# A transformer layer on one core: attention weights loaded as used, fewer filling matmuls, shorter norms

## The chip, the cores and the metric

The kernel runs on one core of one Trainium2 chip. The metric is the device time of one execution in microseconds (us). Five engines work side by side, each through its own list of instructions: TensorE (PE in the rows; PEld is its weight load), VectorE (DVE), ScalarE (ACT), GpSimd (POOL) and SyncE (SP), which only issues transfers here. They are ordered by semaphores alone, which the kernel's author sets by hand.

## The reference

x has 16 batches of 512 tokens of 128 features. The layer is attention, residual and layer norm, then a mixture of experts, residual and layer norm.

```
q1, q2 = [x, x_prev] @ W1_q.T, ... @ W2_q.T        # 16 heads of 4; x_prev is x shifted by one token
k1, k2 = x @ W1_k.T, x @ W2_k.T
q, k = lines(q1, q2), lines(k1, k2)                # six products p1[i]*p2[j] - p1[j]*p2[i],
                                                   # divided by their norm (at least 1e-12)
logits = q . (k @ J6.T) * 6**-0.5                  # J6 reverses the six and flips two signs
attn = softmax over the earlier tokens
y = (attn @ (x @ Wv.T + bv)) @ Wo.T + bo
x1 = layernorm(x + y)
out = layernorm(x1 + shared(x1) + two chosen of eight experts(x1))
```

## The kernel before

The first half works through the sixteen batches one by one. For each, TensorE transposes x (`transpose_x`), projects the points q1, q2, k1, k2 (`project_points`, lines 648 and 650) and the values (`project_values`). ScalarE copies them out. VectorE (`line_terms`) and GpSimd (`line_products`) multiply the six pairs, VectorE subtracts, squares, sums, takes the inverse norms (`inverse_norms`, lines 1264 to 1273) and writes the features (`write_features`, lines 1278 to 1289) in fp16 as a high and a low part. TensorE transposes the features in four groups of four heads (`transpose_feat`, line 672), VectorE copies each group (`copy_feat`, line 1293).

A group's scores are made in five pieces (`scores`, line 701), turned into exponentials by ScalarE (line 1046), masked on the diagonal blocks by GpSimd (`mask`, line 546) and used by TensorE to weigh the values (`weigh`, line 716). After four groups the result is transposed, divided by its sum (`normalise`), transposed again, projected (`project_out`), and VectorE adds the residual and takes mean and variance (`residual`, lines 1310 to 1320). GpSimd takes the inverse root, VectorE writes x1 and its fp16 halves, TensorE makes the router's logits, VectorE chooses two experts (`choose`, `slots`), and GpSimd scatters the rows to the experts' lists by indirect transfers (`dispatch`, line 254), two for each of four tiles. That starts with batch 3, and all these steps of earlier batches are laced into the four groups of the current one.

The order is written out in one function `body` for each engine. A `body` of batch b works on b's scores, on the projections and features of b + 1, on the output of b - 1, the router of b - 2 and the scatter of b - 3. Batches 0 to 3 and the last two stand by themselves, the rest are a loop of two. Some places matter here:

- TensorE makes fifteen times, between `logits(3, 0)` and the first feature transpose of b + 1, twelve filling matmuls whose result no one reads (`stay_busy`, line 683): eight after group 1 has been copied out of PSUM, four after the high part of the features is written. Then the transposes of group 0 wait for the features and for the router's logits to be read, those of group 1 for the residual to be read.
- TensorE's `weigh` of a group waits until all seven masks of that group are done. GpSimd does them in order, between scatters.
- VectorE does the whole of `residual` before the four `copy_feat`, then copies the next x (`copy_xT`, line 1243), then adds the output bias to x (`add_bias`, line 1389).
- ScalarE's `body` begins with `load_x`, which waits for that `add_bias`, and its first exponential stands behind it.

At the start, SyncE issues twelve loads of the attention's weights and biases, in the layout of the reference, and behind them nine of the experts' weights. ScalarE issues the x of batches 0 and 1. GpSimd writes constants: two identities, the first column of xT, two buffers of zeros, counters. TensorE waits for all nineteen constants and all twelve loads, then transposes five weight tiles (line 633), VectorE copies them (lines 1211 to 1222) with reversed order and changed signs of some columns in 24 small operations; the value bias is taken through Wo into the output bias (lines 758 and 1229), Wr is transposed and split (lines 759 to 1233). Only then comes `transpose_x` of batch 0.

The second half, the experts and the last norm, is not touched.

Of the kernel before, what the change touches and what calls it, by code (L numbers as in the profile page):

```python
# [12 lines left out]
FP32 = mybir.dt.float32  # L13
# [21 lines left out]
H_UP = 8.0  # L35
ROW = P + 2
# [33 lines left out]
def block_program(nc, x, W1_q, W2_q, W1_k, W2_k, Wv, bv, Wo, bo, Wr, rb, w_experts, out):  # L70
    NB = x.shape[0]
    ctx = ExitStack()
    with ctx:
# [25 lines left out]
        w_oT = sb("w_oT", [P, P])  # L99
# [13 lines left out]
        wr_raw = sb("wr_raw", [NE, P])  # L113
# [28 lines left out]
        def sb_a(name, shape, dt=FP32):  # L142
# [9 lines left out]
        nhalf = sb_a("nhalf", [P, NT * HH])  # L152
        rs_a = sb_a("rs_a", [P, NT * HH])
        rs_b = sb_a("rs_b", [P, NT * HH])
        w_nat = sb_a("w_nat", [P, 8, P])
        w_allT = sb_a("w_allT", [P, 3 * P])
        w_prevT = sb_a("w_prevT", [P, P])
        bv_col = sb_a("bv_col", [P, 1])
# [23 lines left out]
        wT_full = sem("wT_full"); wT_read = sem("wT_read")  # L182
# [3 lines left out]
        feat_hi = sem("feat_hi"); feat_done = sem("feat_done"); featT_full = sem("featT_full"); featT_read = sem("featT_read")  # L186
# [15 lines left out]
            (w_nat[0:64, 0, :], W1_q[:, 0:P]), (w_nat[64:128, 0, :], W1_k),  # L202
            (w_nat[0:64, 1, :], W2_q[:, 0:P]), (w_nat[64:128, 1, :], W2_k),
            (w_nat[:, 2, :], Wv), (w_nat[0:64, 3, :], W1_q[:, P:2 * P]), (w_nat[64:128, 3, :], W2_q[:, P:2 * P]),
            (w_nat[:, 4, :], Wo),
            (bv_col[:, :], bv.rearrange("(p o) -> p o", o=1)),
            (bo_bc[:, :], bo.partition_broadcast(P)), (wr_raw[:, :], Wr), (rb_bc[:, :], rb.partition_broadcast(P)),
# [268 lines left out]
        def _(pool):  # L476
# [29 lines left out]

            pool.memset(pad_rows[:, :, 0:P + 1], 0.0).then_inc(pad_done, 1)
# [20 lines left out]

            def line_products(c):

                pool.wait_ge(pts_read, 2 * (c + 1))
                pool.wait_ge(prodB_read, c)
                for dst, many, one in products(prodB, 0, 1):
                    pool.tensor_tensor(dst, many, one, ALU.mult).then_inc(prodB_done, 1)  # L534

            def inv_std(c):
                pool.wait_ge(var_done, c + 1)
                pool.tensor_tensor(rstd[:, :], vareps[:, :], minus_half[:, 0:NT], ALU.pow).then_inc(rstd_done, 1)

            def mask(b, g, chunks=range(NCHUNK)):  # L540
                for c in chunks:
                    pool.wait_ge(s_exp, NCHUNK * HP * b + NCHUNK * g + c + 1)
                    pool.sem_inc(parted, 1)
                    for first, step in SQUARES[c]:
                        v = probs[:, g % 2, c, :].rearrange("p (n k) -> p n k", k=P)[:, first::step, :]
                        pool.affine_select(out=v, in_=v, compare_op=ALU.is_ge, fill=0.0, base=0,  # L546
                                           pattern=[[0, v.shape[1]], [1, P]], channel_multiplier=-1).then_inc(masked, 1)
            line_products(0)
# [78 lines left out]
        def _(pe):  # L627
            pe.wait_ge(consts, CONSTS)
            pe.wait_ge(wts_in, 16 * len(loads))
            for j in range(5):  # L630
                if j >= 2:
                    pe.wait_ge(wT_read, j - 1)
                pe.transpose(W[j % 2][:, 0:P], w_nat[:, j, :], ident[:, :]).then_inc(wT_full, 1)
# [42 lines left out]
            def stay_busy(c, b, par, g, times):  # L676

                if c is None:
                    pe.wait_ge(o_read, HP * b + g - 1)
                else:  # L680
                    pe.wait_ge(feat_hi, c + 1)
# [981 lines left out]
```

## Time and profile before

| | us |
|---|---|
| median of 3 runs | 1081.52 |
| lowest and highest | 1076.04 and 1082.41 |
| the profiled execution | 1073.06 |
| its span, first to last instruction | 1071.3 |
| batch loop, first to last copy of x (line 1243) | 18.28 to 544.9 |
| mean granted clock of TensorE | 0.892 |

Times in the rows are microseconds from the start of the span. Busy times of TensorE are partly modelled: a matmul's recorded end is an estimate, its start is not. A row of the timeline gives start, duration, engine, line, operation, what it writes and reads, how many of it were merged (x4), and in brackets how long the engine had stood idle before it and what released it. The granted clock is a share of 2.4 GHz and has two levels here, 1.0 and 0.5 (1.2 GHz); a mean between them is a stretch with both.

### The profile page before, as it was taken

How to read it: one execution, taken by the hardware profiler on the slowest of the kernel's cores; microseconds unless marked ns; L12 is line 12 of the kernel's file. 1: busy time of each engine (PE TensorE's matmuls, PEld its weight loads, DVE VectorE, ACT ScalarE, POOL GpSimd, SP SyncE). 2: the span in 40 equal slices, each digit the busy share in tenths (PEclk: the TensorE clock that was granted, in tenths of full speed). 3: DMA queues.
4: the chain of work that ended last, by engine and by line, in shares of the span. 5: the costliest groups of instructions: out<-in, count | busy, mean ns of one | idle time of the engine just before them, and what ended most of it. 6: DMA issues, size and time to landing. Idle time of an engine off the chain costs nothing.

```text
span 1071.3 us, 25099 instructions
## 1 busy us (share of the span) xinstructions
PE 817.5 (76%) x7852; PEld 511.3 (48%) x7853; DVE 683.4 (64%) x1842; ACT 587.0 (55%) x907; POOL 628.8 (59%) x907
## 2 busy tenths in 40 slices
PE   3489998889989998998889677787787777677400
PEld 2234544445444444444444355676565656555300
DVE  2757688888786788778887556544444434444384
ACT  1367777777666677677767622334444443444336
POOL 5245567778786787778777644024444444444484
PEclk9779999999889999999999987988989888989655
DMA  4000001111110111011100404611313131312195
GB/s 172 11 1 11 21 21 50 37 31 35 39 44 15 49 39 39 20 49 39 39 21 31 139 26 124 160 46 44 95 44 101 39 95 39 95 38 81 31 274 175
DMA packets 88399, 66.04 MB, mean 62 GB/s; under 512 B 8540, under 2 KB 78950, under 8 KB 88336
## 3 DMA queue, kind: packets, MB, share of 16 engines
q1 hardware_dynamic: 62672, 39.77, 13.1%
q0 software_dynamic: 8768, 17.07, 4.8%
q10 hardware_dynamic: 16896, 8.39, 2.6%
q8 instruction: 36, 0.59, 0.2%
q14 instruction: 27, 0.22, 0.1%
HBM read 34.50 MB, written 31.74 MB: 62 GB/s over the span
## 4 chain that ended last, share of the span: by engine, by line
PE 53%; DVE 16%; issue 12%; ACT 8%; another core or an unknown queue 4%; POOL 2%; SPq 2%; DMA 2%; ACTq 1%; DVEq 0%; POOLq 0%
PE O L716 12%; PE S L896 11%; PE S L701 8%; PE O L912 5%; PE O L683 4%; PE W L672 3%; PE W L648 3%; DVE prodA L1249 2%; ACT hid L1160 2%; PE W L741 2%; ACT res L1188 2%; DVE hid L1563 2%; PE W L753 2%; ACT probs L1046 1%
## 5 line engine op out<-in xcount | busy, mean ns | idle before, releaser
L1046 ACT ACTIVATE probs<-S 128x1024 f32<-128x1024 f32 x320 | 323.3, 1035 | 135.6 <-PE S L701 86.3
L546 POOL TENSOR_SCALAR_AFFINE_SELECT probs<-probs 128x256 f32<-128x256 f32 (+1 forms) x448 | 233.8, 547 | 142.7 <-ACT probs L1046 141.0
L600 POOL DMA_INDIRECT z_scratch<-y,rows x144 | 141.4, 982 | 204.6 <-ACT y L1133 167.0
L1563 DVE TENSOR_TENSOR hid<-hid 128x512 f16<-128x512 f32 x104 | 72.0, 692 | 184.5 <-ACT hid L1160 160.1
L716 PE MATMUL O<-probs,v_aug 128*32 128x512 f32 (+3 forms) x2048 | 175.7, 463 | 8.1 <-POOL probs L546 8.1
L1141 ACT ACTIVATE silu<-S 128x512 f32<-128x512 f32 x104 | 62.2, 598 | 204.9 <-PE S L896 150.6
L701 PE MATMUL S<-qkT 32*128 32x512 f16 (+3 forms) x1024 | 138.1, 310 | 31.3 <-PE S L701 18.6
L254 POOL DMA_INDIRECT rows_scratch<-xrow,slot_i x128 | 131.1, 1025 | 44.8 <-issue 28.1
L912 PE MATMUL O<-w_T,hid 128*128 (+1 forms) x1248 | 106.1, 238 | 61.1 <-DVE hid L1563 54.8
L896 PE MATMUL S<-xT_rt,w_T 128*128 128x256 f16 x864 | 127.9, 303 | 20.8 <-issue 14.4
L912 PEld LDWEIGHTS O<-w_T,hid 128*128 128x128 f16 x1248 | 88.6, 107 | 81.6 <-issue 60.5
L896 PEld LDWEIGHTS S<-xT_rt,w_T 128*128 x864 | 88.5, 108 | 44.6 <-issue 27.5
L701 PEld LDWEIGHTS S<-qkT 32*128 32x128 f16 x1024 | 38.7, 92 | 128.2 <-issue 44.9
L716 PEld LDWEIGHTS O<-probs,v_aug 128*32 128x32 f32 x2048 | 55.1, 113 | 78.1 <-issue 57.0
L1160 ACT CAST hid<-hid 128x512 f16<-128x512 f32 x104 | 63.6, 612 | 19.2 <-DVE hid L1540 16.3
L1293 DVE COPY qkT<-W 128x1024 f16<-128x1024 f16 x64 | 43.2, 687 | 47.2 <-PE W L672 47.2
L1540 DVE SCALAR_TENSOR_TENSOR hid<-silu,S 128x512 f32<-128x512 f32 x104 | 70.7, 680 | 0.0
L1053 ACT COPY oT_raw<-O 128x512 f32<-128x512 f32 x64 | 37.4, 585 | 51.5 <-PE O L716 32.5
L1249 DVE TENSOR_TENSOR prodA<-p 128x192 f32<-128x192 f32 (+2 forms) x96 | 48.1, 586 | 25.4 <-ACT p L1031 25.4
L534 POOL TENSOR_TENSOR prodB<-p 128x192 f32<-128x192 f32 (+2 forms) x96 | 54.8, 605 | 14.2 <-ACT p L1031 13.7
L896 PE MATMUL S<-xT_sh,w_T 128*128 128x256 f16 x384 | 54.7, 295 | 10.5 <-DMA x_in<-x_scratch 5.3
L648 PE MATMUL W<-w_allT,xT 128*128 128x256 f32 x128 | 45.3, 438 | 8.7 <-DVE xT L1243 8.7
(158 smaller groups left out, 1219.3 us busy)
## 6 DMA issues: line engine op xcount, KB each, us to landing
rows<-rows_scratch SPq DMA_DIRECT2D x72, 130.0 KB, 2.6
z<-z_scratch SPq DMA_DIRECT2D x32, 256.0 KB, 4.3
x_in<-in_L_attn_x ACTq DMA_DIRECT2D x16, 256.0 KB, 2.8
x_scratch<-x SPq DMA_DIRECT2D x16, 256.0 KB, 2.3
x1T_scratch<-x1T SPq DMA_DIRECT2D x16, 256.0 KB, 2.0
xT_sh<-x1T_scratch SPq DMA_DIRECT2D x16, 256.0 KB, 5.0
x_in<-x_scratch SPq DMA_DIRECT2D x16, 256.0 KB, 5.3
out<-res ACTq DMA_DIRECT2D x16, 256.0 KB, 3.0
```

Of the source, the lines that this page charges most:

```text
L254: pool.indirect_dma_start(out=rows_dram, in_=xrow[:, par, t, k, :], in_offset=None, out_offset=bass.IndirectOffsetOnAxis(ap=slot_i[:, par, ...
L546: pool.affine_select(out=v, in_=v, compare_op=ALU.is_ge, fill=0.0, base=0, pattern=[[0, v.shape[1]], [1, P]], channel_multiplier=-1).then_ ...
L600: pool.indirect_dma_start(out=z_dram, in_=y[:, q, a, :], in_offset=None, out_offset=bass.IndirectOffsetOnAxis(ap=rows[:, q, a, P + 1:P + 2 ...
L648: pe.matmul(w[:, 2 * j * P:2 * (j + 1) * P], xT[:, 1 + t * P:1 + (t + 1) * P], w_allT[:, 0:2 * P], start=True, stop=False, skip_group_chec ...
L701: mm = pe.matmul(S[(g + c) % 2][:, col:col + T - kb * P], k, q, start=True, stop=True)
L716: mm = pe.matmul(O[g % 2][32 * j:32 * j + 32, kb * P:T], v_aug[:, par, kb, 4 * g + j, :], probs[:, g % 2, c, col:col + T - kb * P], start= ...
L896: mm = pe.matmul(S[r % 2][:, k * UNIT:(k + 1) * UNIT], weights(e, w, k), xT[:, a, :], start=(n == 0), stop=(n == 2))
L912: mm = pe.matmul(O[par][:, a * P:(a + 1) * P], hid16[:, par, h, k * UNIT + a * P:k * UNIT + (a + 1) * P], weights(e, w, 4 + k), start=(n = ...
L1046: act.activation(probs[:, g % 2, c, :], S[(g + c) % 2][:, :], ACT.Exp, scale=-SCALE / SPLIT_UP ** 2).then_inc(s_exp, 1)
L1160: act.copy(hid16[:, r % 2, 0, :], hid[:, r % 2, :]).then_inc(hi_done, 1)
L1540: dve.scalar_tensor_tensor(out=hid[:, par, :], in0=silu[:, par, :], scalar=H_UP / UP ** 2, in1=S[par][:, 2 * UNIT:4 * UNIT], op0=ALU.mult, ...
L1563: dve.tensor_tensor(hid16[:, par, 1, :], hid[:, par, :], hid16[:, par, 0, :], ALU.subtract)\
```

## The change

1. The attention's weights come in one array, transposed and with the key columns already reversed. It is loaded in two transfers: the four projections' tiles into `w_allT` (first in SyncE's list), and Wo, Wr and bv into `w_late`. Two small loads remain beside them. The five transposes, their copies and the transpose of Wr go; three sign changes on VectorE stay.
2. TensorE waits for four constants instead of nineteen and starts with x of batch 0. The bias product moves behind the first values. GpSimd's first `line_products` moves ahead of the pad rows and of the constants of the second half.
3. `stay_busy` is called once with four matmuls instead of twelve; the wait for the high part of the features goes.
4. `residual` is cut in two: the addition stays, the statistics (`variance`) move between the second and the third `copy_feat`. `add_bias` moves from behind `copy_xT` to between the third and the fourth `copy_feat`.
5. The inverse norms take nine operations instead of thirteen.

```
@@ TensorE
-            pe.wait_ge(consts, CONSTS)
-            pe.wait_ge(wts_in, 16 * len(loads))
-            for j in range(5):
-                if j >= 2:
-                    pe.wait_ge(wT_read, j - 1)
-                pe.transpose(W[j % 2][:, 0:P], w_nat[:, j, :], ident[:, :]).then_inc(wT_full, 1)
+            pe.wait_ge(consts, 4)
...
-            pe.wait_ge(wT_read, 5)
-            pe.wait_ge(bv_spread, 1)
-            pe.matmul(W1[:, 0:P], bv_cols[:, :], w_oT[:, :], start=True, stop=True).then_inc(wT_full, 1)
-            pe.transpose(W0[:, 0:NE], wr_raw[:, :], ident[0:NE, 0:NE]).then_inc(wT_full, 1)
-            pe.wait_ge(wT_read, 7)
             transpose_x(0, 0)
+            pe.wait_ge(signs_done, 3)
             project_points(0, 0)
             project_points(0, 1)
             project_values(0)
+            pe.wait_ge(bv_spread, 1)
+            pe.matmul(W1[:, 0:P], bv_cols[:, :], w_oT, start=True, stop=True).then_inc(bo_full, 1)
+            pe.wait_ge(consts, CONSTS)
+            pe.wait_ge(bo_read, 1)
...
-                    stay_busy(None, b, par, 2, 8)
-                    stay_busy(b + 1, b, par, 2, 4)
+                    stay_busy(b, par, 2, 4)
@@ SyncE
+            sp.dma_start(w_allT[:, :], w_attention[:, 0:4 * P]).then_inc(w_in, 16)
             for dst, src in loads:     # now w_late, bo_bc, rb_bc
@@ ScalarE
             copy_points(0, 1)
+            act.wait_ge(consts, CONSTS)
             copy_values(0, 0)
@@ VectorE, start
+            dve.wait_ge(w_in, 16)
+            both = w_allT[:, 0:2 * P].rearrange("p (j s h c) -> p j s h c", j=2, s=2, c=4)
+            for cols in (both[:, :, 0, :, 1], both[:, :, 1, :, 0],
+                         w_prevT.rearrange("p (s h c) -> p s h c", s=2, c=4)[:, :, :, 1]):
+                dve.tensor_scalar(cols, cols, -1.0, None, ALU.mult).then_inc(signs_done, 1)
+            def spread_bias():
+                dve.wait_ge(wts_in, 16 * len(loads))
+                dve.tensor_copy(bv_cols[:, :], spread(bv_col, 1, P)).then_inc(bv_spread, 1)
+            def small_constants():   # waits for consts; Wr's two halves, iota_e, rb4, then bo_bc after bo_full
...
             copy_xT(0)
+            spread_bias()
             line_terms(0)
+            small_constants()
             subtract_terms(0)
@@ VectorE, inverse norms
                 chain(dve.tensor_scalar(nrm[:, :], nrm[:, :], 1e-24, None, ALU.max))
-                dve.tensor_scalar(nhalf[:, :], nrm[:, :], -0.5, None, ALU.mult)
-                chain(dve.tensor_scalar(rs_b[:, :].bitcast(I32), nrm[:, :].bitcast(I32), 1, None,
-                                        ALU.logical_shift_right))
-                chain(dve.tensor_scalar(rs_a[:, :].bitcast(I32), rs_b[:, :].bitcast(I32), -1.0, float(0x5f3759df),
+                chain(dve.tensor_scalar(rs_a[:, :].bitcast(I32), nrm[:, :].bitcast(I32), -0.5, ROOT_SEED,
                                         ALU.mult, ALU.add))
-                for _ in range(3):       # three steps of three operations
+                error()                  # two operations
+                chain(dve.scalar_tensor_tensor(...))
+                error()
+                chain(dve.scalar_tensor_tensor(...))
+                chain(dve.scalar_tensor_tensor(...))
@@ VectorE, body
                     for g in range(HP):
                         copy_feat(b + 1, 1 - par, g)
                         lower_weights(b, g)
+                        if g == 1 and not first:
+                            variance(b - 1)
+                        if g == 2:
+                            add_bias(b + 1, 1 - par)
                 if ahead(b):
                     copy_xT(b + 2)
-                if not last:
-                    add_bias(b + 1, 1 - par)
```

## Rows read from the trace of the kernel before

**Rows 1.** The page: TensorE's granted clock, tenths of full, in 40 slices
```profile
PEclk9779999999889999999999987988989888989655
```

**Rows 2.** Timeline of the start: start, duration, engine, line, operation
```profile
0.79 0.99 ACTq L1071 DMA_DIRECT2D x_in<-in_L_attn_x  x2
...
9.87 0.33 POOL L505 MEMSET next_slot<- 128x1 f32 x8
...
11.87 0.66 PE L633 MATMUL W<-ident,w_nat 128*128 128x128 f32 x2 [11.87 <-DMA rb_bc<-in_L_ffn_rb]
...
16.45 0.29 DVE L1229 TENSOR_TENSOR bo_bc<-W,bo_bc 128x128 f32<-128x128 f32 x1 [0.95 <-PE W L758]
...
17.02 0.17 DVE L1237 COPY rb<-rb_bc 128x32 f32<-128x32 f32 x1
...
17.07 1.12 PE L638 MATMUL W<-ident,x_in 128*128 128x128 f32 x4 [0.46 <-DVE wr_T L1233]
...
19.03 1.22 PE L648 MATMUL W<-w_allT,xT 128*128 128x256 f32 x2 [0.84 <-DVE xT L1243]
...
25.22 3.40 POOL L534 TENSOR_TENSOR prodB<-p 128x192 f32<-128x192 f32 x6 [11.44 <-ACT p L1031]
...
28.72 0.96 DVE L1254 TENSOR_TENSOR prodA<-prodA,prodB 128x768 f32<-128x768 f32 x1 [0.60 <-POOL prodB L534]
```

**Rows 3.** Busy time by stretch, two batches: PE, PEld, DVE, ACT, POOL, clock, DMA
```profile
292.90:332.90 40.00, 36.06 (x319) 18.03 (x317) 28.68 (x82) 24.76 (x31) 28.09 (x43) 0.87 0.10 33
369.30:404.00 34.70, 31.49 (x320) 16.70 (x319) 28.62 (x83) 24.63 (x31) 27.74 (x43) 1.00 0.12 38
```

**Rows 4.** Timeline of TensorE, fillers in two batches and what follows them
```profile
321.50 4.45 PE L683 MATMUL O<-qkT,ident 128*128 128x512 f16 x12
...
394.25 2.76 PE L683 MATMUL O<-qkT,ident 128*128 128x512 f16 x12
396.85 0.61 PE L672 MATMUL W<-ident,feat 128*128 128x128 f16 x8
...
398.59 1.06 PE L716 MATMUL O<-probs,v_aug 128*32 128x512 f32 x8
```

**Rows 5.** Timeline of VectorE: features' last copy, feature groups' copies
```profile
395.01 0.25 DVE L1289 COPY feat<-feat 128x384 f16<-128x384 f16 x1
...
397.77 1.30 DVE L1293 COPY qkT<-W 128x1024 f16<-128x1024 f16 x2
400.25 0.69 DVE L1293 COPY qkT<-W 128x1024 f16<-128x1024 f16 x1 [1.18 <-PE W L672]
```

**Rows 6.** Timeline of GpSimd in the same batch: masks of group 2
```profile
391.27 3.35 POOL L546 TENSOR_SCALAR_AFFINE_SELECT probs<-probs 128x256 f32<-128x256 f32 x4
...
397.05 1.35 POOL L546 TENSOR_SCALAR_AFFINE_SELECT probs<-probs 128x256 f32<-128x256 f32 x3
```

**Rows 7.** Transfers of the first 45 us: count, KB each, us to landing
```profile
w_T<-in_w_experts SPq DMA_DIRECT2D x9, 384.0 KB, 7.9
x_in<-in_L_attn_x ACTq DMA_DIRECT2D x2, 256.0 KB, 3.3
```

**Rows 8.** Timeline of VectorE at the start: the inverse norms
```profile
31.96 0.23 DVE L1265 TENSOR_SCALAR nhalf<-nrm 128x128 f32<-128x128 f32 x1
...
32.35 0.23 DVE L1268 TENSOR_SCALAR rs_a<-rs_b 128x128 int32<-128x128 int32 x1
...
35.23 0.29 DVE L1273 SCALAR_TENSOR_TENSOR rs_a<-rs_b,rs_a 128x128 f32<-128x128 f32 x1
```

**Rows 9.** Line 683 alone: count, duration min/median/max in ns, first and last start
```profile
L683 PE MATMUL O<-qkT,ident x180: 379/379/634, 69.4 to 573.4; 128*128 128x512 f16 x180
```

**Rows 10.** Timeline of ScalarE: the first exponential of a batch
```profile
295.03 1.02 ACT L1046 ACTIVATE probs<-S 128x1024 f32<-128x1024 f32 x1 [2.10 <-DVE xres L1389]
```

**Rows 11.** Busy time by stretch, around the first feature transposes, columns as above
```profile
38.60:41.90 3.30, 2.91 (x27) 2.66 (x28) 1.67 (x5) 0.00 (x0) 0.00 (x0) 0.50 0.00 0
41.90:45.30 3.40, 2.15 (x18) 1.46 (x16) 2.53 (x4) 0.00 (x0) 0.00 (x0) 0.98 0.00 0
```

More of the change, by code:

```diff
@@ L505, in _, with line_products, inv_std, mask @@
                 pool.memset(next_slot[:, e:e + 1], float(e * CAP)).then_inc(consts, 1)
+            def line_products(c):
+                pool.wait_ge(pts_read, 2 * (c + 1))
+                pool.wait_ge(prodB_read, c)
+                for dst, many, one in products(prodB, 0, 1):
+                    pool.tensor_tensor(dst, many, one, ALU.mult).then_inc(prodB_done, 1)
+            def inv_std(c):
+                pool.wait_ge(var_done, c + 1)
+                pool.tensor_tensor(rstd[:, :], vareps[:, :], minus_half[:, 0:NT], ALU.pow).then_inc(rstd_done, 1)
+            def mask(b, g, chunks=range(NCHUNK)):
+                for c in chunks:
+                    pool.wait_ge(s_exp, NCHUNK * HP * b + NCHUNK * g + c + 1)
+                    pool.sem_inc(parted, 1)
+                    for first, step in SQUARES[c]:
+                        v = probs[:, g % 2, c, :].rearrange("p (n k) -> p n k", k=P)[:, first::step, :]
+                        pool.affine_select(out=v, in_=v, compare_op=ALU.is_ge, fill=0.0, base=0,
+                                           pattern=[[0, v.shape[1]], [1, P]], channel_multiplier=-1).then_inc(masked, 1)
+            line_products(0)
             pool.memset(pad_rows[:, :, 0:P + 1], 0.0).then_inc(pad_done, 1)
@@ L527, in _ @@
                 pool.memset(base8[:, e:e + 1], float(e * CAP - (UNIT - 1))).then_inc(consts2, 1)
[L529 to L548, printed above, removed]
             def last_batch(b):
@@ L1269, in inverse_norms, with error @@
                                         ALU.mult, ALU.add))
-                for _ in range(3):
+                def error():
                     chain(dve.tensor_tensor(rs_b[:, :], rs_a[:, :], rs_a[:, :], ALU.mult))
-                    chain(dve.tensor_tensor(rs_b[:, :], rs_b[:, :], nhalf[:, :], ALU.mult))
-                    chain(dve.scalar_tensor_tensor(out=rs_a[:, :], in0=rs_b[:, :], scalar=1.5, in1=rs_a[:, :],
-                                                   op0=ALU.add, op1=ALU.mult))
+                    chain(dve.tensor_tensor(rs_b[:, :], rs_b[:, :], nrm[:, :], ALU.mult))
@@ new lines, in inverse_norms @@
+                error()
+                chain(dve.scalar_tensor_tensor(out=rs_a[:, :], in0=rs_b[:, :], scalar=-ROOT_FIRST, in1=rs_a[:, :],
+                                               op0=ALU.add, op1=ALU.mult))
+                error()
+                chain(dve.scalar_tensor_tensor(out=rs_c[:, :], in0=rs_b[:, :], scalar=-10.0 / 3.0 * ROOT_GAIN ** 2,
+                                               in1=rs_b[:, :], op0=ALU.add, op1=ALU.mult))
+                chain(dve.scalar_tensor_tensor(out=rs_a[:, :], in0=rs_c[:, :], scalar=5.0 * ROOT_GAIN ** 4,
+                                               in1=rs_a[:, :], op0=ALU.add, op1=ALU.mult))
@@ L1311, in residual, with variance @@
                                   ALU.add).then_inc(y_read, 1)
+            def variance(c):
                 dve.wait_ge(y_read, c + 1)
@@ L1436, in body @@
                 if last:
+                    variance(NB - 2)
                     read_logits(NB - 3)
@@ L1572, in _ @@
             residual(NB - 1, 1)
+            variance(NB - 1)
             early(3)
```

101 lines of the change are left out of this document (42 added, 59 removed).

## The prediction

> **What bounds the kernel now.** I read the page first. The reader is to see in its row of granted clocks that TensorE runs near full clock in most slices of the span and low in the first [rows 1]. So two stretches are worth a closer look: the start, where nothing runs at full pace, and the attention loop, whose fifteen groups of filling matmuls the change cuts.
>
> The timeline of the start shows one chain. The x of batch 0 is asked for at 0.79, but TensorE's first instruction comes at 11.87 and is released by the landing of the last small load. Then come five weight transposes with their copies on VectorE, the bias product and the transpose of Wr. Only at 17.07 is x transposed, and at 19.03 projected [rows 2].
>
> In the loop I took one batch that ran wholly at full clock, 34.7 us from one copy of x to the next, and one that did not, 40.0 us at 0.87 [rows 3]. In the first, TensorE walks its list nearly without a gap: twelve fillers from 394.25, the first transposes of the next batch's features at 396.85, and the weighting of group 2 at 398.59 [rows 4]. The question is who arrives next if the fillers are gone. VectorE has the features ready at 395.26 [rows 5]. GpSimd finishes the masks of group 2 at 398.40, only 0.19 before TensorE weighs them [rows 6]. So this loop is bound by TensorE's order of work, with GpSimd two tenths of a microsecond behind it.
>
> **The start.** Before the first projection, five weight transposes, their copies, the bias product and the transpose of Wr go, and the wait for all loads becomes a wait for one. The x load (256 KB) lands 3.3 after its issue [rows 7], so at about 4.1. The identity is ready by then, since GpSimd writes it first of all the constants, which end at 10.20 [rows 2]. The weights' first transfer is also 256 KB and goes at 0.8, beside the two x loads. Its landing is not in the trace: 4.1 if it costs what x costs, 8.7 if it costs the 7.9 of an expert load of 384 KB [rows 7]. I take 5.0, near x, because no queue stands ahead of it as one does ahead of the experts. Transposed from 4.2, x would be projected 1.96 later, as before [rows 2], at 6.2. The weights and their three sign flips on VectorE, none of which should pass the 0.29 of the larger 128x128 addition [rows 2], fit before x's copy in that time. So 6.2 instead of 19.03: 12.8 earlier (9.1 if the weights land at 8.7, 13.0 if the clock helps). All constants, for which ScalarE now waits before the values and VectorE inside its own list, are done at 10.20, while GpSimd's line products move from 25.22 to 12.4, so this wait costs nothing; its margin is 2.2. GpSimd's pad rows and their two DMAs move behind those products, and the scatter that needs them is three batches away. VectorE's spreading of the bias waits for the three loads left; all twelve had landed at 11.87, before VectorE's products would begin. The nine expert loads move ahead with the queue, and no one waits for them here. The bias product moves behind the values on TensorE, which then has nothing to do until the features come.
>
> Five small operations now stand on VectorE between its products and the subtraction. Their like ran from 16.45 to 17.19; with the waits between them I count 0.9. VectorE stood 0.60 there anyway, waiting for GpSimd [rows 2], so they add 0.3. The last of them waits for the bias product, which TensorE ends while VectorE is still at its own products.
>
> The norms lose four of thirteen steps: the halving and the shift, 0.39 together, and two of the nine chained steps, which follow each other every 0.32 [rows 8]. That is 1.0 here, on the path. The start gains 12.8 - 0.3 + 1.0 = 13.5 (9.8 to 14.0).
>
> **Fillers.** 180 fillers [rows 9], twelve in each of 15 batches, become 60. At full clock one costs (396.85 - 394.25) / 12 = 0.217, so eight are 1.74 a batch; in the half-clock batch twelve take 4.45, so eight are 2.97 [rows 4]. What comes next:
> - The features. They land at 395.26, when four fillers end at 394.25 + 0.87 = 395.12. Alone, that would cap the gain. The norms' 1.0 brings them to 394.2, before the fillers' end, so this cap goes; the norms are worth nothing more in the loop than this.
> - The statistics. VectorE now takes the residual, copies two groups, does the statistics, copies the third, adds the bias, copies the fourth. Before, the first copy waits for the statistics until 397.77 [rows 5], though its transposes start at 396.85 and need 0.6. This wait goes. Residual and statistics together fill VectorE from 395.26 to 397.77; the statistics, the longer part, fall between the second copy and the third, where VectorE stood idle 1.18 for TensorE [rows 5]. I cost them at nothing. If that cover is short, the third copy is late by up to a microsecond, and TensorE needs nothing of it before the feature transposes end. GpSimd takes the variance only at the start of the next batch.
> - The bias addition. ScalarE stands 2.10 for it at the start of each batch [rows 10]. Moved ahead, it frees the first exponential, but the projected points come from TensorE, which does not wait for that; I count 0.3, bounds 0 and 2.1.
> - GpSimd's masks. TensorE would reach the weighting 1.74 earlier, but the masks have only 0.19 to give. They could come earlier: the four masks from 391.27 take 3.35 where three others take 1.35 [rows 6], because VectorE works on the features beside them, and that work moves forward by 1.0. Some of the excess of 3.35 - 4 x 0.45 = 1.55 may go; from 0 to 1.1, I take 0.6.
>
> So a batch of this kind gains 0.3 + 0.3 + 0.6 = 1.2 (0.2 to 2.0), with 0.3 the usual margin of the masks. Seven of the fifteen are such, with margins from 0.16 to 0.87. In the other eight (three before the scattering begins, five with a half-clock stretch) the masks are over 1.3 ahead; there I take 2.0 each (1.1 to 3.0). The loop: 7 x 1.2 + 8 x 2.0 = 24.4 (10 to 38).
>
> **The clock** is the one price the trace does not show. Fewer fillers mean that more of TensorE's work after them is feature transposes. In the stretch from 38.6 to 41.9 TensorE did only feature transposes at 0.50, and the next stretch was granted 0.98 [rows 11]: transposes raised it. So I take no loss; the bounds are none and the 5.3 that separate the two batches of [rows 3].
> The Trainium skill (TensorE: Matmul & The Clock Gate, Part 4: PE-mode transpose) says that a transpose doesn't count as busy for the clock gate as a matmul does; by that, the four fillers would be followed by work that lets the clock fall, which is the slower rival below, at 1120. Here the trace does not agree, by the 0.50 and 0.98 just named.
>
> **The sum.** The profiled execution took 1073.1, of which 1071.3 is its span. 1073.1 - 13.5 - 24.4 = 1035.2. That execution lies 8.5 under the median of the runs, 1081.5; I keep this distance and forecast 1043.
>
> **Rivals.**
> - *The masks decide.* If GpSimd gains nothing, the seven batches gain 0.2 to 0.9 and the others 1.4: 7 x 0.4 + 8 x 1.4 = 14. Then 1073.1 - 13.5 - 14 + 8.5 = 1054. For it: the margin of 0.19, and that masks and feature writes go on colliding, only elsewhere. Against: eight batches have room. 0.22.
> - *Everything counts.* If masks come as early as TensorE, and the norms' 1.0 shortens the path too, a batch gains 2.8 and the loop 42: 1026. For it: VectorE had stood in TensorE's way with its late copy. Against: the masks. 0.13.
> - *The clock pays it back in part,* and the loop gains nothing: 1073.1 - 13.5 + 8.5 = 1068. For it: five of the batches fall already. 0.06.
> - *Slower: the clock falls at the fillers.* The half-clock batch lost 5.3 for some 10 us at half (0.13 of its 40 us lost means 0.26 of them at half), 0.5 per microsecond. If each batch ran at half from its fillers to the copy of x, 394.3 to 404.0 [rows 3, 4], it would lose 5 more, 75 in all, against 38 won: 1081.5 + 37, about 1120. It decides from 5 us of half clock more in each batch. Against: [rows 11]. 0.04.
> The forecast itself has 0.55.
>
> **Numbers.** The range leaves out the slower rival and the clock's partial one, and takes in the other rivals and the bounds: 1024 to 1058. A change of 1%, 11 us, is about what a measurement of this kernel can tell from none. The start alone brings over that, so faster has the first three cases and a little of the clock's partial one, 0.91; the same has the rest of that, 0.05; slower 0.04.
>
> **What would show it.** TensorE's first projection near 6 instead of 19; the first features 13.5 earlier. In a full-clock batch: four fillers of 0.22, feature transposes straight behind them, and a new wait of TensorE at the weighting of group 2, ended by a mask, of some 0.5. If there is no such wait, the masks' term was too careful; if it is over 1.2, they decided. ScalarE's wait for the bias addition gone. A full-clock batch of 33.5 instead of 34.7. The forecast is wrong if half-clock stretches follow the fillers in most batches, or if the weights land after 9.

## The result, and the profile after

The changed kernel took **1044.7 us** (median of ten runs, 1038.2 to 1050.4) against 1075.3 before (ten runs, 1070.0 to 1088.4): a ratio of 0.971, interval 0.967 to 0.975. Its profiled execution took 1045.6, 27.4 less than the 1073.1 of before. Of these, 10.0 are the start (second copy of x at 33.9, before at 43.9), 16.5 the loop from there to the last copy of x (484.5, before 501.0), and 1 all the rest.

The start of the changed kernel, from its timeline (start, duration, engine, line, operation, tiles, count, idle time before and what ended it):

```profile
1.95 3.50 POOL L494 MEMSET feat<- 128x4096 f16 x1
...
4.45 4.56 DVE L1205 TENSOR_SCALAR w_allT<-w_allT 128x32 f32<-128x32 f32 x3 [4.45 <-DMA w_allT<-in_w_attention]
...
5.40 3.50 POOL L495 MEMSET v_aug<- 128x4096 f32 x1
...
5.41 1.08 PE L636 MATMUL W<-ident,x_in 128*128 128x128 f32 x4 [5.41 <-DMA x_in<-in_L_attn_x]
...
6.53 2.48 DVE L1225 COPY xT<-W 128x512 f32<-128x512 f32 x1
...
9.19 1.19 PE L646 MATMUL W<-w_allT,xT 128*128 128x256 f32 x2 [2.69 <-DVE xT L1225]
...
27.91 0.25 DVE L1274 COPY feat<-feat 128x384 f16<-128x384 f16 x1
```

The weights landed at 4.45, sooner than the 5.0 I took, and the projection began at 9.19 instead of 19.03 [rows 2], but not at 6.2. Two things are late. The x of batch 0 is there at 5.41, not at 4.1. And three sign flips of 32 columns needed 4.56, the copy of x behind them in VectorE's list 2.48: both end at 9.01, just after GpSimd's second large zero fill (8.90). That fill stood in the kernel before too, where no one waited for VectorE then. The features end at 28.16, 10.7 sooner than before.

A batch of the loop that runs at full clock, its TensorE, GpSimd and VectorE in the timeline:

```profile
234.37 0.79 POOL L527 TENSOR_SCALAR_AFFINE_SELECT probs<-probs 128x256 f32<-128x256 f32 x2
235.38 1.55 POOL L527 TENSOR_SCALAR_AFFINE_SELECT probs<-probs 128x256 f32<-128x256 f32 x2 [0.22 <-ACT probs L1040]
...
237.31 0.25 DVE L1274 COPY feat<-feat 128x384 f16<-128x384 f16 x1
...
237.40 1.04 PE L678 MATMUL O<-qkT,ident 128*128 128x512 f16 x4
238.28 0.61 PE L670 MATMUL W<-ident,feat 128*128 128x128 f16 x8
...
239.36 1.36 POOL L527 TENSOR_SCALAR_AFFINE_SELECT probs<-probs 128x256 f32<-128x256 f32 x3
...
240.78 1.06 PE L711 MATMUL O<-probs,v_aug 128*32 128x512 f32 x8 [0.69 <-POOL probs L527]
```

These rows answer to [rows 4 to 6]. Four fillers, feature transposes straight behind them, and then the foreseen wait: TensorE stands 0.69 at the weighting of group 2 until the last mask. In the stretches between two copies of x (busy time of PE, PEld, DVE, ACT and POOL, then granted clock) one sees what remained and what went:

```profile
135.94:174.41 38.47, 32.97 (x311) 17.56 (x309) 30.42 (x81) 26.52 (x32) 26.69 (x44) 0.91 0.11 35
174.41:212.44 38.03, 34.27 (x311) 17.91 (x309) 28.27 (x79) 25.28 (x30) 25.83 (x42) 0.87 0.12 36
212.44:246.18 33.74, 29.77 (x311) 15.88 (x309) 28.41 (x78) 24.79 (x31) 26.89 (x43) 1.00 0.13 41
246.18:280.37 34.19, 29.92 (x311) 15.90 (x311) 28.88 (x79) 25.14 (x31) 27.14 (x43) 1.00 0.12 39
```

Two batches took 38, near the two slowest of before (37.7 and 40.1); from 212 on every batch is at full clock, 33.74 and 34.19 in turn but for one of 34.74. Before, full-clock batches took 34.66 and 35.2 in turn, and half-clock stretches came in all parts of the loop: 44.4 us of it between the second and the last copy of x, now 34.6 (summed from the records of the granted clock).

### The profile page after: what moved, and what is told of

It is laid out like the page before. It is cut to its first block, busy times and chain, and to the rows that moved or that the text cites. A ratio compares the mean times of both kernels' runs of the same rounds, so it can differ in the third digit from the quotient of the medians.

```text
span 1043.8 us, 24732 instructions
## 1 busy us (share of the span) xinstructions
PE 782.3 (75%) x7726; PEld 494.9 (47%) x7727; DVE 675.9 (65%) x1755; ACT 589.3 (56%) x907; POOL 619.8 (59%) x907
## 3 DMA queue, kind: packets, MB, share of 16 engines
q1 hardware_dynamic: 62032, 39.77, 13.5%
## 4 chain that ended last, share of the span: by engine, by line
PE 47%; issue 15%; DVE 14%; ACT 9%; another core or an unknown queue 5%; POOL 4%; DMA 2%; SPq 1%; ACTq 1%; DVEq 0%; POOLq 0%
PE O L711 13%; PE S L890 10%; PE S L696 7%; PE O L906 5%; PE W L646 4%; ACT probs L1040 3%; ACT hid L1155 2%; PE W L670 2%; PE W L736 2%; POOL probs L527 2%; PE W L648 2%; DVE hid L1556 2%; DVE hid L1533 1%; ACT res L1183 1%
## 5 line engine op out<-in xcount | busy, mean ns | idle before, releaser
L711 PE MATMUL O<-probs,v_aug 128*32 128x512 f32 (+3 forms) x2048 | 172.9, 457 | 16.2 <-POOL probs L527 16.2
L256 POOL DMA_INDIRECT rows_scratch<-xrow,slot_i x128 | 128.5, 1004 | 45.0 <-issue 27.7
L890 PE MATMUL S<-xT_rt,w_T 128*128 128x256 f16 x864 | 125.7, 301 | 24.0 <-issue 17.0
L1047 ACT COPY oT_raw<-O 128x512 f32<-128x512 f32 x64 | 37.4, 585 | 48.3 <-PE O L711 29.0
```

Of the source, the lines that this page charges most:

```text
L256: pool.indirect_dma_start(out=rows_dram, in_=xrow[:, par, t, k, :], in_offset=None, out_offset=bass.IndirectOffsetOnAxis(ap=slot_i[:, par, ...
L711: mm = pe.matmul(O[g % 2][32 * j:32 * j + 32, kb * P:T], v_aug[:, par, kb, 4 * g + j, :], probs[:, g % 2, c, col:col + T - kb * P], start= ...
L890: mm = pe.matmul(S[r % 2][:, k * UNIT:(k + 1) * UNIT], weights(e, w, k), xT[:, a, :], start=(n == 0), stop=(n == 2))
```

## The experiments

Three groups, each on one chip. All numbers of the table but the time are from one profiled execution each, so a small difference in half clock can be that of the execution; the time is a median: of 10 runs for p1, p2, p3 and p13, of 4 for the others. "Full" are full-clock batches in the later loop, odd and even (the loop body holds two). The experts' stretch is from the first transposed row to TensorE's last instruction; no variant touches its code.

| kernel | time | second copy of x | loop | half clock in it | full, odd / even | experts |
|---|---|---|---|---|---|---|
| before | 1075.3 | 43.9 | 501.0 | 44.4 | 34.66 / 35.2 | 314.6 |
| changed | 1044.7 | 33.9 | 484.5 | 34.6 | 33.75 / 34.19 | 316.1 |
| p1 twelve fillers | 1068.2 | 33.9 | 506.7 | 48.3 | 34.70 / 35.13 | 313.6 |
| p2 masks first | 1070.8 | 33.1 | 516.8 | 91.8 | none | 310.4 |
| p3 thirteen-step norms | 1076.5 | 35.2 | 513.1 | 65.0 | 34.57 / none | 310.8 |
| p4 small zero fills | 1040.4 | 32.0 | 482.1 | 30.7 | 33.75 / 34.18 | 310.1 |
| p5 old places | 1030.8 | 33.7 | 479.3 | 27.3 | 33.67 / 34.5 | 305.9 |
| p6 no fillers | 1042.2 | 33.5 | 489.9 | 54.6 | 33.73 / 34.5 | 304.8 |
| p9 start alone | 1071.5 | 34.5 | 512.7 | 61.4 | 34.60 / none | 305.0 |
| p10 eight fillers | 1038.0 | 33.9 | 488.6 | 34.6 | 34.11 / 34.5 | 305.7 |
| p14 changed again | 1039.1 | 33.5 | 484.3 | 27.3 | 33.73 / 34.4 | 304.9 |
| p12 old places, small fills | 1033.6 | 31.4 | 483.0 | 37.1 | 33.65 / 34.5 | 305.0 |
| p11 scatters apart | 1068.5 | 33.7 | 516.0 | 99.2 | none | 303.4 |
| p13 p11 and p12 | 1049.3 | 31.7 | 497.4 | 78.4 | none / 33.50 | 304.6 |

The kernel before had medians of 1074.4, 1074.5 and 1061.5 in the three groups; in the last two its runs spread from 1055 to 1084 and from 1051 to 1082, so there I compare variants with each other. The experts' stretch takes 303 to 306 us in these two groups, in the changed kernel too, against 310 to 316 elsewhere: that goes with the group of runs, each on its chip, and not with the variant.

**p1 and p3: one half of the loop's change undone.**

```
-                    stay_busy(b, par, 2, 4)
+                    stay_busy(b, par, 2, 12)
```

> The changed kernel with twelve fillers again, in one group behind the copy of group 1; all else as changed. Masks theory: TensorE now waits 0.69 at the weighting of group 2 for GpSimd's masks, so of the eight fillers' 1.74 that much hides in the wait; a full-clock batch goes from 34.0 to 35.0 (mean of two neighbours) and the total from 1045 up by 13 to 17, to about 1060, and the wait at the weighting is gone. Rival 1, the fillers' whole time counts: 35.7 a batch, total about 1071. Rival 2, the gain came from elsewhere (statistics, bias addition): a batch stays at 34.0, total 1045.

p3 has the old inverse norms, thirteen steps and three rounds, in the changed kernel:

```
-                error()
...
+                for _ in range(3):
+                    chain(dve.tensor_tensor(rs_b[:, :], rs_a[:, :], rs_a[:, :], ALU.mult))
+                    chain(dve.tensor_tensor(rs_b[:, :], rs_b[:, :], rs_c[:, :], ALU.mult))
+                    chain(dve.scalar_tensor_tensor(out=rs_a[:, :], in0=rs_b[:, :], scalar=1.5, in1=rs_a[:, :],
+                                                   op0=ALU.add, op1=ALU.mult))
```

> The changed kernel with the thirteen-step norms of before. Masks theory: the features land 1.0 to 1.3 later in a batch, TensorE's first feature transpose comes 0.4 to 0.8 later, and most of that is taken from the 0.69 that it waits for masks; the start is 1.0 longer; a batch 34.0 to 34.3, total 1045 to 1050. Rival, the norms lie on the loop's path: 1.0 a batch, 35.0, total about 1061.

p1 measured 1068.2 (ratio to before 0.994, 0.990 to 0.999), p3 1076.5 (1.003, 0.999 to 1.006). Twelve fillers cost 0.95 in an odd full-clock batch and old norms 0.82; undoing either gives back nearly all that both together win over before (0.91). So only the later of two chains counts, and neither cut is worth anything alone. In p1 the later chain is TensorE's own list, and its wait for the masks is gone. In p3 it is GpSimd's: GpSimd and TensorE in the odd batch that starts at 213.68.

```profile
241.43 1.35 POOL L527 TENSOR_SCALAR_AFFINE_SELECT probs<-probs 128x256 f32<-128x256 f32 x3
...
242.84 1.06 PE L711 MATMUL O<-probs,v_aug 128*32 128x512 f32 x8 [1.22 <-POOL probs L527]
```

The last mask of group 2 ends 29.10 into this batch, in the changed kernel 28.28: 0.82 later, the whole loss, and the wait of 0.69 has become 1.22. So the norms pay in the loop by bringing the masks forward, a term of the prediction, and not by the features' landing, where it counted 0.14 for them (395.26 against 395.12). The expectation for p3, 34.0 to 34.3, took the masks to stay where they were and missed.

In p1, 14 batches at 0.95 make 13 of the 22.2 that its loop lost; 13.7 us more at half clock go with the rest. In p3, 14 batches at 0.82 make 11 of 28.6. Where the rest went shows in its even batches, 42.45 and 38.10 where the changed kernel has 34.19:

```profile
213.68:248.24 34.56, 29.96 (x311) 15.79 (x309) 29.04 (x82) 25.01 (x31) 27.81 (x43) 1.00 0.13 40
248.24:290.69 42.45, 35.82 (x311) 18.84 (x311) 28.35 (x82) 25.45 (x31) 26.36 (x43) 0.84 0.10 32
290.69:325.27 34.58, 29.96 (x311) 15.80 (x309) 29.06 (x82) 25.02 (x31) 27.86 (x43) 1.00 0.12 38
325.27:363.37 38.10, 31.60 (x311) 17.05 (x309) 28.35 (x83) 25.17 (x31) 25.97 (x43) 0.96 0.11 35
```

In the timeline of the batch of 42.45, VectorE and TensorE:

```profile
252.23 0.18 DVE L1336 TENSOR_SCALAR rt_prob<-rt_prob 128x32 f32<-128x32 f32 x1 [3.29 <-issue]
254.43 0.18 DVE L1341 TENSOR_REDUCE rmax<-rt_prob 128x4 f32<-128x32 f32 x1 [2.02 <-issue]
...
258.56 0.19 PE L798 MATMUL W<-picks,tri 128*128 128x32 f16 x1 [2.51 <-DVE picks L1346]
```

VectorE stands 3.29 and then 2.02 with no wait that the profile shows, right behind the copy of x in the first batch of a loop pass; TensorE then stands 2.51 for VectorE's picks, and stretches of half clock follow, 3.4 to 17 us in such a batch. This repeats in all four even batches of the later loop (42.45, 38.10, 42.96, 38.35): together 25 us more than four of 34.2. p9, with the same norms, has the like (1.6 and 2.3 at 247 and 250), the kernel before has not. A line of p3's DMA queues, from 260 to 500, suggests why:

```profile
q14 instruction: 15, 0.12, 0.2%
```

In this stretch of the loop p3 and p9 move 15 packets each on the queue that carries instructions, all other kernels none while their loops run; in the batch of 42.45 one packet falls into each of VectorE's two idle times. So the body with four more steps on VectorE seems to fetch part of its instructions anew in each pass, and VectorE to wait for them. That is read from two traces and was not tested; the 25 us are then no price of the norms' arithmetic.

**p2: masks first.** GpSimd's last two masks of group 2 go ahead of the scatter of tile 2, to take away the 0.69.

```
                     if g == 2:
+                        mask(b, 2, (3, 4))
                         if sends(b):
                             dispatch(pool, b - 3, 1 - par, (2,))
-                        mask(b, 2, (3, 4))
```

> The changed kernel, but GpSimd makes the last two pieces' masks of group 2 before it scatters tile 2, not after. Masks theory: they come 2.2 earlier, TensorE's wait of 0.69 at the weighting goes, a full-clock batch falls from 34.0 to 33.3 and the total by 8 to 10, to about 1036. Rival, something else is just as late (the exponentials of that group, VectorE's copies, or the masks of group 3): the wait moves there, a batch stays at 34.0 and the total at 1045.

It took 1070.8 (ratio to before 0.996, 0.992 to 0.999), a clear miss. Timeline of GpSimd, TensorE, VectorE and ScalarE:

```profile
243.15 0.98 POOL L256 DMA_INDIRECT rows_scratch<-xrow,slot_i  x1 [0.16 <-issue]
...
244.38 1.06 PE L711 MATMUL O<-probs,v_aug 128*32 128x512 f32 x8
...
246.98 0.97 POOL L256 DMA_INDIRECT rows_scratch<-xrow,slot_i  x1 [0.30 <-issue]
247.95 1.48 POOL L527 TENSOR_SCALAR_AFFINE_SELECT probs<-probs 128x256 f32<-128x256 f32 x4
248.89 0.44 PE L711 MATMUL O<-probs,v_aug 128*32 128x128 f32 x5 [1.03 <-issue]
248.98 0.69 DVE L1278 COPY qkT<-W 128x1024 f16<-128x1024 f16 x1 [2.61 <-remote]
249.04 1.02 ACT L1040 ACTIVATE probs<-S 128x1024 f32<-128x1024 f32 x1 [3.37 <-remote]
```

The weighting of group 2 starts without a wait (244.38). But now four scatters stand in a row, 243.15 to 247.95, and TensorE stops for 1.03 before the last five matmuls of that same group, where its list has no wait and the profile shows none; VectorE and ScalarE stand too, released at 248.98 and 249.04 by something that the profile does not name. So this is no wait for the masks of group 3, as the rival for p2 allowed and as p11's expectation takes it. With the scatters set apart, in p11 and p13, the stop does not come; what holds the engines is not shown. Seven of this kernel's fifteen half-clock stretches begin in the last 1.5 us of a batch, five of them behind a stop at this place and two in early batches that scatter nothing yet; that the stop brings the five was not tested alone.

**p4: small zero fills.** Only the columns that nothing else writes are filled.

```
-            pool.memset(feat[:, :, :], 0.0).then_inc(consts, 1)
+            pool.memset(feat[:, :, 4 * LINE:FEAT], 0.0).then_inc(consts, 1)
```

(and the same for `v_aug`).

> The changed kernel, but GpSimd zeroes only the columns of the feature and value buffers that are not written later (8 of 32 and 24 of 32) instead of all: 3.5 and 3.5 us before. Port theory: VectorE's three sign changes and its copy of x took 4.56 and 2.48 only because GpSimd was in its two big memsets; with memsets of about 0.9 and 2.6 they end near 5.5, the sign changes end before 6, x's copy takes 0.7 and ends at 7.2, and the first projection starts at 7.3 instead of 9.19. The total falls by 1.9, within the noise. Rival, the sign changes are slow by themselves (columns four apart): they take 4.5 still, and the first projection stays at 9.2.

Timeline of the start:

```profile
2.84 2.66 POOL L495 MEMSET v_aug<- 128x3072 f32 x1
4.48 1.13 DVE L1205 TENSOR_SCALAR w_allT<-w_allT 128x32 f32<-128x32 f32 x3 [4.48 <-DMA w_allT<-in_w_attention]
...
6.56 0.69 DVE L1225 COPY xT<-W 128x512 f32<-128x512 f32 x1 [0.95 <-PE W L636]
...
7.40 1.19 PE L646 MATMUL W<-w_allT,xT 128*128 128x256 f32 x2 [0.88 <-DVE xT L1225]
```

The flips end 0.1 behind the shorter fill, the copy of x takes its 0.69, and the projection starts 1.8 sooner, near the 7.3 expected. So GpSimd's fills held the flips. Whether they also held the copy, or it only queued behind the flips, the traces don't tell. The Trainium skill (SBUF — State Buffer, section "Who interferes with whom") says that a VectorE operation in a two-port mode and a GpSimd operation share a port pair as an exclusive lock, and that the one behind blocks for the whole instruction; both traces agree for the flips, 4.56 and 1.13. Issued at 4.45, in the first large fill, they stayed held through the second as well.

**p5, p6, p9, p10: the other parts.** p5 puts statistics and bias addition back:

```
-                        if g == 1 and not first:
-                            variance(b - 1)
-                        if g == 2:
-                            add_bias(b + 1, 1 - par)
                 if ahead(b):
                     copy_xT(b + 2)
+                if not last:
+                    add_bias(b + 1, 1 - par)
```

(with `variance(b - 1)` again right behind the residual).

> The changed kernel with the statistics back right behind the residual and the bias addition back behind the copy of x; start, fillers and norms as changed. Theory A (each part is worth what it frees on the path at full clock): the first two copies of feature transposes wait for the statistics again, some 1.5 us longer, of which the masks' 0.69 at the weighting of group 2 hides a part, and ScalarE's wait of about 2 us at the start of a batch is back: a full-clock batch 34.3 to 34.8 instead of 33.97, half clock as in the changed kernel (34.6 us in the loop), time 1050 to 1057. Theory B (the parts are worth little on the path, and each alters the batch's rhythm so that TensorE's half-clock stretches come back, at some 0.45 us for each us of them): the same full-clock batch, but half-clock stretches spread over batches 5 to 15, 50 us or more of them in the loop, and 1060 to 1078.

p6 drops the `stay_busy` call, p10 sets its count to 8:

> The changed kernel without any filler (four a batch before). Theory A: TensorE waits 0.69 for the masks of group 2 already, so 0.87 us less work before that wait only lengthens it to about 1.5: a full-clock batch of 33.9 to 34.0, time 1040 to 1046. Theory B: the stretch between TensorE's last logits and the features is then empty, it takes the clock down, half-clock stretches of 60 us or more in the loop, 1060 or more. A third reading, that the fillers cost nothing and do nothing, would give the same as A with the clock's pattern unchanged.

> The changed kernel with eight fillers a batch instead of four. Theory A: four more cost 0.87 us, of which 0.69 takes the place of the wait for the masks: a full-clock batch of 34.1 to 34.3, time 1046 to 1050. With twelve it was 34.9 and 1068, so by A alone the step from eight to twelve would be the other 0.7 a batch, 10 us. Theory B: the batch grows as in A, and the time follows the half clock: 1047 if the loop stays at full clock from batch 5, up to 1070 if not; the half-clock microseconds in the loop (34.6 with four, 48.3 with twelve) tell which.

p9 keeps the start alone, with the edits of p1, p3 and p5 together:

> The changed kernel's start alone: twelve fillers, the norms of thirteen steps, statistics and bias addition in their old places. Theory A: the start is worth its 10.0 us and the loop nothing, 1064 to 1067 beside 1075 before, full-clock batches of 34.9 as before. Theory B: the same full-clock batches, but the half clock falls elsewhere than before, so anything from 1055 to 1080, in proportion to the half-clock microseconds in the loop (44.4 before) at some 0.45 each.

p5 missed theory A on the good side. Its odd full-clock batch is that of the changed kernel, though ScalarE waits again for the bias:

```profile
242.42 1.02 ACT L1040 ACTIVATE probs<-S 128x1024 f32<-128x1024 f32 x1 [2.10 <-DVE xres L1377]
```

In an odd batch the wait for the masks is as in the changed kernel (0.7), so both moves are worth nothing there; in an even one they are worth 0.3 at most (34.5 against 34.19, and 34.4 in p14). Eight fillers cost 0.4 in an odd batch and next to nothing in an even one, and leaving all out gains nothing, as theory A had it: below four, the wait for the masks takes what the fillers leave (1.24 in p6 instead of 0.69). Without any, half clock is 54.6 against 27.3 to 34.6, and the loop is not shorter for it. p9 brings the 9.4 of the start in the profile, but its loop grew by 11.7, with 17 more at half clock, and 1071.5 beside 1074.5 says nothing clear.

**p14, p12, p11, p13: what binds the batch.** p12 joins p5 and p4. p11 is p2 with the scatter of tile 3 also moved, behind the batch's last mask:

```
                 mask(b, 3, (3, 4))
+                if sends(b):
+                    dispatch(pool, b - 3, 1 - par, (3,))
```

> The changed kernel itself, on the same chip as the three others of this group, since the stretch of the experts, whose code no variant touches, took 304.8 to 305.9 us in the four variants of the last group and 310 to 316 in those before. If the chip makes that difference, the changed kernel here may have another time than 1044.7 (1035 to 1045) with its loop still 484 to 485 us and full-clock batches of 33.97; if the old places really make the kernel 14 us faster, the next run stays below this one by about that.

> The changed kernel with the statistics and the bias addition in their old places and with the two large zero fills of the start cut to the columns that are never written. Theory A (parts add on the path): 1.9 us earlier from the start, nothing from the places (the full-clock batch was 34.1 as against 33.97), so 2 us under the changed kernel of this group. Theory B (the old places keep TensorE's clock up): some 14 us under it, with less than 30 us of half clock in the loop.

> The changed kernel with GpSimd's last two masks of group 2 ahead of the scatter of tile 2, as in the earlier run, and with the scatter of tile 3 moved behind the last mask of the batch, where GpSimd stood 0.6 and 1.9 idle, so that the two scatters no longer stand together before the masks of group 3. Theory A (GpSimd's list binds the batch): TensorE's 0.7 wait at the weighting of group 2 goes and the 1.03 at group 3 does not come: a full-clock batch of 33.0 to 33.3, loop 472 to 476, time 8 to 13 us under the changed kernel of this group. Theory B (a shorter wait changes the rhythm and the half clock returns, 91.8 us of it in the loop in the earlier run): loop 500 or more, time 15 us or more over it.

> Both of the last two edits together. Theory A: the sum of their gains, 10 to 15 us under the changed kernel of this group. Theory B: the time follows the half clock in the loop, at some 0.5 for each microsecond of it above or below that of the changed kernel, whatever the full-clock batch gains.

The changed kernel took 1039.1 here (1061.5 before), with experts as short as p5's, so much of p5's 14 was the chip. p12 took 1033.6 (1031.5 to 1036.1, the changed kernel 1035.4 to 1043.9), 5.5 less, of which the start gives 2.1. It is the fastest of this group, below every run of before; that it gains more than the start's 2.1 over the changed kernel is not shown, as the four runs of each overlap.

p11 (1068.5) and p13 (1049.3) decide the question of the masks, in two halves. Even full-clock batches of p13 take 33.50 against 34.5 in p12: with no wait at groups 2 and 3, a batch is 1.0 shorter, so GpSimd's list did bind it. And the odd ones take 38.1:

```profile
277.10:315.20 38.10, 33.43 (x311) 17.51 (x309) 31.62 (x78) 24.70 (x31) 24.68 (x43) 0.87 0.11 35
315.20:348.70 33.50, 29.82 (x311) 15.88 (x309) 28.28 (x79) 25.04 (x31) 27.63 (x43) 1.00 0.12 39
```

From the timeline of p13, an even batch (from 243.60), a line of an odd one (from 205.43) and the odd one of 38.10:

```profile
248.81 3.12 DVE L1233 TENSOR_TENSOR prodA<-p 128x192 f32<-128x192 f32 x6 [0.38 <-ACT p L1027]
249.04 3.38 POOL L515 TENSOR_TENSOR prodB<-p 128x192 f32<-128x192 f32 x6
...
210.19 5.56 DVE L1357 TENSOR_SCALAR place_i<-place_i 128x8 int32<-128x8 int32 x1
...
282.20 6.67 DVE L1233 TENSOR_TENSOR prodA<-p 128x192 f32<-128x192 f32 x6 [0.39 <-ACT p L1027]
282.42 2.96 POOL L515 TENSOR_TENSOR prodB<-p 128x192 f32<-128x192 f32 x6
...
285.34 2.06 POOL L527 TENSOR_SCALAR_AFFINE_SELECT probs<-probs 128x256 f32<-128x256 f32 x5
...
289.44 1.94 PE L738 MATMUL W<-ident,oT_raw 128*128 128x128 f32 x8 [3.00 <-DVE next_slot L1368]
```

```profile
282.20:287.40 5.20, 4.15 (x51) 2.16 (x47) 5.20 (x1) 4.64 (x6) 5.20 (x12) 1.00 0.00 0
287.60:297.80 10.20, 8.37 (x42) 4.11 (x46) 9.33 (x29) 3.11 (x4) 2.71 (x5) 0.50 0.00 1
```

The same six products of VectorE take 3.12 in one batch and 6.67 in the other: there the first of the six alone lasts to 287.62, until GpSimd has done its own six products and five masks without a gap (287.40), and the other five take 1.2. The slots of the routing, behind them in VectorE's list, are late; TensorE, at full clock until then, stands 3.00 for them, and 1.2 us into that wait the clock is granted at half, for 10.2. In the odd batch from 205.43 the operation held is another, a step of 8 columns ahead of the products that takes 0.17 elsewhere (5.56), with the same wait and fall behind it. In p11 it is so in every batch from 214 on (products of 6.2 to 6.8, waits of 2.3 to 2.8), in the changed kernel in none (3.0 in all). So the new loss hangs on VectorE being held beside GpSimd's unbroken run, and not on the removed wait as such, as my theory B had it: the even batches of p13 lack the wait too and lose nothing. The Trainium skill (SBUF — State Buffer, "Who interferes with whom") says that a VectorE operation with two inputs in SBUF contends with a GpSimd operation that reads SBUF; the 6.67 agrees. Why the two engines take turns in one batch and not in the next, with 0.22 and 0.23 between their starts, stays open.

## Why the prediction was right, and where it was not

The forecast of 1043 lay 1.7 from the measured 1044.7, but two errors met in it. Its own sum from the profiled execution was 1035.2, and the profiled execution of after took 1045.6: 10.4 more. The 8.5 that I added because that execution lay under the median shown covered this by chance; the median of all ten runs of before lies only 2.2 above it, that of after 0.9 below its own. That the total came so close is luck; the terms miss as follows.

- **Start: 13.5 foreseen, 10.0 measured.** The weights' landing, the constants and the norms came as foreseen or sooner (norms from 22.07 to 24.84). The first projection came 3.0 late, by two steps. One is "three sign flips ..., none of which should pass the 0.29": they were priced by a row in which GpSimd did not hold VectorE, and p4 gave back 1.8 of the 3.0 by cutting the fills. The other 1.2 is x: priced at the 3.3 of [rows 7], it landed at 5.41 instead of 4.1, now beside 256 KB of weights (that these slow it is likely, not tested). With p4's short fills the projection waits for x alone and comes at 7.40, still 1.2 late. So the features were 10.7 earlier, not 13.5, and the second copy of x, behind them in a stretch at half clock, 10.0.
- **Fillers and norms:** together as foreseen, but by the masks: p1 and p3 show that each caps the other. What the features' landing, for which the prediction named a cap, costs in p3 is hidden behind the wait for the masks.
- **Masks:** the foreseen wait stands at 0.69 (0.5 foreseen; over 1.2 would have meant that they decide). The four masks of 3.35 [rows 6] take 2.34 now, 1.0 less against 0.6 taken; p3 puts what the norms bring there at 0.82. A full-clock batch gained 0.96 against 1.2. The 0.3 for the bias addition was wrong in the odd batches, by p5; without it the term was 0.9. So the masks bind the full-clock batch, as the rival had it, but they came forward, which the rival did not grant them.
- **Statistics:** priced at nothing on the path, which the odd batches of p5 confirm, but the early copies that I also counted on gain nothing. In the first three batches, where VectorE lowers expert weights too, the bias addition in its new place delays the fourth copy, and x's transposes wait for it. Waits of TensorE from 60 to 136 in the changed kernel (who waited for whom: total, times, longest):

```profile
PE W L636 <- DVE qkT L1278: 4.5, 3, 1.5
```

  The same wait in p12 (and p5), where the addition is in its old place:

```profile
PE W L636 <- DVE qkT L1278: 2.7, 3, 0.9
```

- **The eight other batches: 2.0 each foreseen, 14.8 instead of 16 in all.** The first three gained 0.87, 0.88 and 0.69. The five with a half-clock stretch gained 12.3 together, one of them losing 1.3.
- **The seven full-clock batches: 8.4 foreseen, 1.7 measured.** Five gained 0.9 to 1.0 each and the seventh lies behind the last copy of x, but one without half clock before now has two stretches of it and lost 3.0: the larger part of what the loop lacks (16.5 against 24.4) is half clock in a new place, a loss that the prediction put at nothing.
- **Clock: "no loss".** No stretch of half clock followed the fillers in the later loop, so the slower rival did not come. But my reason was weak: [rows 11] showed feature transposes at 0.50 and then 0.98, and in the changed kernel the same transposes ran at 0.50 and what followed too (first two lines); in p5 what followed ran at 0.98 (last two):

```profile
28.30:32.00 3.70, 3.69 (x32) 3.14 (x32) 2.08 (x3) 0.00 (x0) 0.00 (x0) 0.50 0.00 0
32.00:35.00 3.00, 1.98 (x7) 1.14 (x8) 1.76 (x3) 0.00 (x0) 0.00 (x0) 0.50 0.00 0
...
28.30:32.00 3.70, 3.41 (x32) 3.16 (x32) 2.07 (x4) 0.00 (x0) 0.00 (x0) 0.50 0.00 0
32.00:35.00 3.00, 1.75 (x11) 1.00 (x10) 2.10 (x4) 0.00 (x0) 0.00 (x0) 0.98 0.00 0
```

In five of the fourteen kernels (before, p4, p5, p6, p9) the clock rose as these 32 transposes ended, with nothing else on TensorE for some 12 us before them; in the other nine it rose 5 to 9 us later. So transposes alone can raise it, and cannot be counted on to; what decides is not shown. The rule quoted in the prediction (the Trainium skill, TensorE: Matmul & The Clock Gate, Part 4) agrees with the nine and not with the five. What brings the half clock at 18 to 20 us into a batch of before and of p1, behind a wait of 1.4 that the changed kernel has too, is open.

## What to carry to other kernels

Two chains that run side by side must be cut together: measure each cut alone before you credit either. And look in the trace at what the uncut one waits for: p3's total says little of the norms, as 25 of its 28.6 us are idle times and half clock of another kind. Price a small VectorE operation by a row with the same neighbours on GpSimd: beside a fill the flips took four times as long, beside a run of masks the products twice. When a wait is removed, look for the next late producer in a full batch of the new trace: here 1.0 of gain at full clock turned into 3.00 of waiting and 10 us at half clock.

## What the runs showed of the hardware

- GpSimd's fills of 4096 columns took 3.50 each, and VectorE's flips issued beside them ended only with them: three took 4.56 instead of 1.13, the copy behind them 2.48 instead of 0.69.
- VectorE's six products of 192 columns took 1.40 with GpSimd idle (p3), 3.0 with GpSimd's products beside them, 6.67 when they did not take turns. One VectorE operation was held through eleven GpSimd operations in a row (p13).
- TensorE's clock fell in p3, p11 and p13 in or right behind waits of 2.3 to 3.1 in an otherwise full stretch. What half clock costs: a batch of p12 with 10.2 us of it took 38.24 against 33.65, 0.45 for each, one of before 40.06 against 34.66, 0.53 for each.
- 32 feature transposes alone raised the clock in five kernels and not in nine.
- A loop body with four more VectorE steps (p3, p9) moved 15 instruction packets from 260 to 500, the others none in their loops, and VectorE stood 1.5 to 3.3 at a time, with no wait shown, in each pass.
- The unchanged experts' stretch took 303 to 306 on two chips and 310 to 316 in the other runs.
